# A fused two-layer kernel on eight cores: one block for cross attention and recurrence, bf16 bias rows, a new order at the back, and the input gate's product on DVE

## Chip, cores and metric

One Trainium2 chip, eight cores, each with its own eighth of the batch (8 of 64 sequences). All cores run the same program and exchange nothing. The metric is the device time of the slowest core, in microseconds (us).

## What is computed

Two layers, each with a residual for every part. Per core the activations are 512 rows of 128 numbers (8 sequences of 64 positions).

```python
x = x + L0_xattn(layernorm(x), ctx, ctx)        # one head of 128, softmax((q k)/32) v
x = x + L0_attn(layernorm(x))                   # three gated recurrent layers (RG-LRU)
x = x + L0_ffn(layernorm(x))                    # 8 experts, each takes its 16 best rows of a sequence
x = x + L1_xattn(ctx, ctx, layernorm(x), mask)  # 16 heads of 8
x = x + L1_attn(layernorm(x))                   # projection, conv of 4 taps, diagonal SSM, + its own input
x = x + L1_ffn(layernorm(x))                    # 8 experts, all computed, weighted by a top-2 softmax
# one recurrent layer of L0_attn:
x_conv = cb + sum(xp[:, k:k + Lx, :] * cw[:, k] for k in range(4))
r_t, i_t = sigmoid(x_conv @ wrw.T + wrb), sigmoid(x_conv @ wiw.T + wib)
a_t = a_base ** (8.0 * r_t)
b_t = sqrt(clip(1.0 - a_t * a_t, 1e-06)) * (i_t * x_conv)
h = scan(a_t, b_t);  out = rmsnorm(h @ wow.T, nw)
```

## The kernel before

The 512 rows of a core are four tiles of 128 rows; two tiles are a half. Nearly everything is done per half (u = 0, 1), so that one half's work can fill the other's waits. The program has four blocks, one after the other, with every engine's instructions written per block:

- **a, cross attention of layer 0** (`stage_cross0`, L223 on). It issues nearly all input transfers (x, the context, the packed weights in three cuts, the experts' weights) from SP, and three of them from ACT. Its order is written by hand, half 0 then half 1 for each step: normalise, transpose (L293), keys (L297), queries (L300), then for both halves the scores (L308), the row maximum (L406), the exponentials (L351), transposes (L314), the products with the context (L322) and the sum into x (L418).
- **b, recurrence** (`stage_recurrence`, L530). Its order on every engine comes from `recurrence_order` (L471) and `schedule` (L422), a planner that gives each task an engine, a length and its needs, and always takes the task that can start first. A layer of a half is: four taps on DVE (L728, L735), two gate products on PE (L602), the two sigmoids as exp, ln, exp on ACT (L640, L645, L649), `a2` (L652), `left` on DVE (L724), `ln` and `root` on ACT, `loga` (L713), `sum` (a scan, L718), `step` (L721), `decay` on ACT (L661), `ix` on GpSimd (the input gate times the convolved input, L701), `drive` (L742), `scan` (L746), the output product on PE (L613), square, mean (L618), logvar, rs, and `norm` (L750). PE's waits are filled with matmuls of bf16 ones and zeros into a bank that nobody reads (`keep_warm`, L460, "warmers").
- **c, experts of layer 0** (`stage_experts0`, L761): routing by a top-16 search on DVE, then eight experts, whose products keep PE dense.
- **d, the back** (`stage_back`, L1232): cross attention with 16 heads, the SSM, and the eight experts of layer 1, ordered by `back_order` (L1125) and `plan` (L1073). `EARLIER` (L1109) is a table of numbers per half that is added to a task's rank. Sixteen units k run energy (L1370, L1376), `top` (L1681), `prob` (L1553), `probT` (L1385), copies, and `attend` (L1398). The SSM part of a half has three bias products that start a PSUM bank: `xp_bias` and `c_bias` (L1428, two fp32 products of 256 columns each) and `o_bias` (L1463, one of 256). The experts part has `up` (L1504 to L1506, twelve products), `gelu` (L1611) and `down` (L1519, eight products of 128 columns).

Every layernorm has the same three steps: statistics on DVE (`row_stats`, L178 to L183), the reciprocal root on GpSimd (`row_rstd`, L187: add, then power), and scaling on DVE (L198).

At the end of a block all engines meet; then `give_back` (L64) clears the block's semaphores from GpSimd, and all engines meet a second time before the next block starts:

```python
    def give_back():
        nc.clear_and_free_semaphores(taken)
        nc.all_engine_barrier()
```

ACT holds one set of function tables at a time. Blocks a and b use one that has exp and ln. c loads one for silu (L934). d loads one with exp and tanh at its start (L1531), and one with gelu and tanh after the last `prob` (L1535).

Of the kernel before, what the change touches and what calls it, by code (L numbers as in the profile page):

```python
# [35 lines left out]
LAYERS, TAPS = 3, 4  # L36
E0, CAP, I0 = 8, S // 8 * 2, 512
# [22 lines left out]
def semaphores(nc, ctx, prefix):  # L60

    taken = []

    def give_back():  # L64
        nc.clear_and_free_semaphores(taken)
        nc.all_engine_barrier()  # L66

    ctx.callback(give_back)

    def sem(name):  # L70
        taken.append(nc.alloc_semaphore(prefix + name))
# [18 lines left out]
class Chip:  # L90


    def __init__(self, nc, ctx):
        self.nc = nc

# [11 lines left out]
        self.neghalf = sb("neghalf", [P, TILES])  # L107
# [79 lines left out]
def row_rstd(chip, steps, mv, ve, rstd, u, rstd_ready):  # L187
# [18 lines left out]
def norm_rstd(chip, pool, steps, u, mv_ready, rstd_ready):  # L206
    pool.wait_ge(mv_ready, u + 1)
    row_rstd(chip, steps, chip.mv, chip.ve, chip.rstd, u, rstd_ready)
# [14 lines left out]
def stage_cross0(chip, a):  # L223
# [3 lines left out]
    WARM = 10  # L227
    W_CUT = [0, AT["bk"][1], AT["router0"][1], PACKED]
    with ExitStack() as ctx:
# [17 lines left out]
        bank_xq = banks("xq", [P, 2, HALF])  # L247
        bank_k = banks("k", [P, HB * KV])
        bank_s = banks("s", [P, TPH, KV])
        bank_po = banks("po", [P, 2, HALF])  # L250
        made, zeroed, owned = sem("made"), sem("zeroed"), sem("owned")
        xT_ps, xT_sb, q_ps, q_sb, k_ps, k_sb = (sem(n) for n in ("xT_ps", "xT_sb", "q_ps", "q_sb", "k_ps", "k_sb"))
        scores, top_ready, prob_sb, probT_ps, probT_sb, o_ps = (
            sem(n) for n in ("scores", "top", "prob_sb", "probT_ps", "probT_sb", "o_ps"))
        bq_ready, rate_e, rate_l = (sem(n) for n in ("bq", "rate_e", "rate_l"))
        mv_ready, rstd_ready, xn_ready = sem("mv"), sem("rstd"), sem("xn")
        dve_steps, pool_steps = sem("dve"), sem("pool")
        block = ctx.enter_context(nc.Block())
        both = range(HALVES)

        @block.sync
        def _(sp):
# [14 lines left out]
            sp.wait_ge(zeroed, 4)  # L277
            for t in range(TPH):
                sp.dma_start(chip.b_out[0:1, t, :], a["b_out"]).then_inc(chip.bias_in, 16)
                sp.dma_start(chip.b2[E1 * t:E1 * t + E1, t, :], a["b2"]).then_inc(chip.bias_in, 16)  # L280
            sp.dma_start(chip.rb_row[0:1, :], a["router_b"]).then_inc(chip.bias_in, 16)
            sp.dma_start(chip.bias_row[0:1, :], a["bias_row"]).then_inc(chip.bias_in, 16)

        @block.tensor
        def _(pe):

            pe.wait_ge(made, 5)
            for _ in range(WARM):
                nc.tensor.matmul(bank_po[0][:, 0, 0:P], chip.ones[:], chip.ones[:], start=True, stop=True)
# [1600 lines left out]
```

## Time and profile before

| | us |
|---|---|
| median of 3 runs | 238.49 |
| lowest, highest | 238.08, 240.5 |
| the profiled execution, slowest core | 237.24 |
| its span (first to last instruction, core 7) | 235.5 |
| spans of the eight cores | 230.9 to 235.5 |
| PE busy | 205.6 (87%) |
| DVE busy | 133.0 (56%) |
| ACT busy | 120.4 (51%) |
| GpSimd busy | 39.6 (17%) |

The span runs from a core's first to its last instruction; the device time has 1.7 us more around it. Times in rows are us from the span's start. PE's work after 30 us holds many warmers, so a busy PE is not by itself a PE that anyone waits for: what a change is worth is read from who waits for whom in each stretch.

### The profile page before, as it was taken

How to read it: one execution, taken by the hardware profiler on the slowest of the kernel's cores; microseconds unless marked ns; L12 is line 12 of the kernel's file. 1: busy time of each engine (PE TensorE's matmuls, PEld its weight loads, DVE VectorE, ACT ScalarE, POOL GpSimd, SP SyncE). 2: the span in 40 equal slices, each digit the busy share in tenths (PEclk: the TensorE clock that was granted, in tenths of full speed). 3: DMA queues.
4: the chain of work that ended last, by engine and by line, in shares of the span. 5: the costliest groups of instructions: out<-in, count | busy, mean ns of one | idle time of the engine just before them, and what ended most of it. 6: DMA issues, size and time to landing. Idle time of an engine off the chain costs nothing.

```text
span 235.5 us, 4046 instructions; the slowest of 8 cores (230.9 to 235.5 us)
## 1 busy us (share of the span) xinstructions
PE 205.6 (87%) x1449; PEld 165.7 (70%) x1449; DVE 133.0 (56%) x408; ACT 120.4 (51%) x323; POOL 39.6 (17%) x94
## 2 busy tenths in 40 slices
PE   6582599997828899996999999999999999999993
PEld 6251345444416399983688998797789999999992
DVE  1636568988644635225667387865867464436312
ACT  2350295968524133323698474670656555555650
POOL 2704020111131260002109611001300001000000
PEclk9957579999995799999999999997999999999998
DMA  6999999600000000000000000000000000000000
GB/s 138 275 331 340 344 342 352 238 0 0 0 4 0 0 1 3 0 0 3 0 4 0 3 0 0 3 1 0 3 0 0 3 1 0 25 1 3 0 0 22
DMA packets 2923, 14.38 MB, mean 61 GB/s; under 512 B 325, under 2 KB 1623, under 8 KB 2136
## 3 DMA queue, kind: packets, MB, share of 16 engines
q1 hardware_dynamic: 2344, 13.26, 17.1%
q10 hardware_dynamic: 560, 0.87, 1.5%
q8 instruction: 11, 0.18, 0.3%
q14 instruction: 8, 0.07, 0.1%
HBM read 13.87 MB, written 0.26 MB: 60 GB/s over the span
## 4 chain that ended last, share of the span: by engine, by line
PE 45%; ACT 5%; DVE 1%; issue 1%; POOL 0%; DVEq 0%; ACTq 0%; POOLq 0%
PE d_bk L1519 12%; PE d_bk L1398 5%; PE d_bk L463 4%; PE d_bk L1504 3%; PE d_bk L1456 3%; PE d_bk L1506 3%; PE d_bk L1505 3%; PE d_bk L1385 2%; PE d_bk L1376 2%; ACT d_prob L1553 2%; ACT d_h L1611 2%; PE d_bk L1428 2%; PE d_bk L1469 1%; ACT c_qd L1545 1%; PE d_bk L1434 1%
## 5 line engine op out<-in xcount | busy, mean ns | idle before, releaser
L1611 ACT ACTIVATE d_h<-d_bk,c_w 128x256 f32<-128x256 f32 x64 | 25.1, 477 | 20.9 <-PE d_bk L1506 20.9
L1519 PE MATMUL d_bk<-c_w,d_h 128*128 128x128 f32 x256 | 30.3, 275 | 0.1
L1519 PEld LDWEIGHTS d_bk<-c_w,d_h 128*128 128x128 f32 x256 | 29.5, 192 | 0.7 <-ACT d_h L1611 0.6
L463 PE MATMUL b_warm<-c_ident_b 128*128 128x512 bf16 x89 | 23.6, 389 | 0.0
L1504 PE MATMUL d_bk<-d_fT_hi,c_w_hi 128*128 128x256 f32 x64 | 19.6, 306 | 0.9 <-ACT d_h L1611 0.9
L1553 ACT ACTIVATE d_prob<-d_bk,d_negtop 128x128 f32<-128x128 f32 x64 | 17.9, 383 | 4.4 <-DVE d_negtop L1681 4.4
L1506 PE MATMUL d_bk<-d_fT_hi,d_w_lo 128*128 128x256 f32 x64 | 18.0, 281 | 0.0
L1505 PE MATMUL d_bk<-d_fT_lo,c_w_hi 128*128 128x256 f32 x64 | 17.9, 280 | 0.0
L463 PE MATMUL d_bk<-c_ident_b 128*128 128x512 bf16 x54 | 15.3, 393 | 1.4 <-PEq L66 1.4
L1398 PEld LDWEIGHTS d_bk<-c_v,d_probT 128*128 128x128 f32 x128 | 15.9, 193 | 0.9 <-ACT d_probT L1560 0.7
L1398 PE MATMUL d_bk<-c_v,d_probT 128*128 128x18 f32 x128 | 15.9, 258 | 0.1
L1785 DVE SCALAR_TENSOR_TENSOR c_x<-d_bk,d_comb,c_x 128x128 f32<-128x128 f32 x32 | 9.7, 345 | 10.7 <-PE d_bk L1519 10.7
L463 PEld LDWEIGHTS b_warm<-c_ident_b 128*128 128x128 bf16 x89 | 9.0, 101 | 9.1 <-issue 1.3
L1504 PEld LDWEIGHTS d_bk<-d_fT_hi,c_w_hi 128*128 128x128 f32 x64 | 12.1, 189 | 2.3 <-issue 2.0
L1681 DVE TENSOR_REDUCE d_negtop<-d_bk 128x4 f32<-128x512 f32 x16 | 10.4, 685 | 5.0 <-PE d_bk L1376 4.9
L1064 DVE TENSOR_TENSOR c_h<-c_silu,c_u 128x512 f32<-128x512 f32 x8 | 5.5, 688 | 13.4 <-PE c_u L895 13.2
L1505 PEld LDWEIGHTS d_bk<-d_fT_lo,c_w_hi 128*128 128x128 f32 x64 | 12.1, 189 | 0.1
L1506 PEld LDWEIGHTS d_bk<-d_fT_hi,d_w_lo 128*128 128x128 f32 x64 | 12.1, 188 | 0.0
L1643 POOL TENSOR_TENSOR d_w_lo<-c_w,c_w_hi 128x512 fp32r<-128x512 f32 x8 | 9.9, 1261 | 11.0 <-DVE c_qd L1677 11.0
L1744 DVE CAST d_fT_hi<-d_fT_e 128x256 fp32r<-128x256 f32 x16 | 4.7, 291 | 11.2 <-ACT d_fT_e L1596 10.3
L701 POOL TENSOR_TENSOR b_g<-b_sig,b_xc 128x256 f32<-128x256 f32 x6 | 4.8, 803 | 32.7 <-ACT b_sig L649 32.7
L1631 POOL TENSOR_SCALAR d_ve<-c_mv 128x2 f32<-128x2 f32 x4 | 0.8, 191 | 54.9 <-DVE c_mv L183 54.9
(290 smaller groups left out, 448.1 us busy)
## 6 DMA issues: line engine op xcount, KB each, us to landing
c_w<-ffn_w SPq DMA_DIRECT2D x2, 2048.0 KB, 19.9
c_gate<-ffn_gate SPq DMA_DIRECT2D x1, 2048.0 KB, 28.0
c_up<-ffn_up SPq DMA_DIRECT2D x1, 2048.0 KB, 33.7
c_down<-ffn_down SPq DMA_DIRECT2D x1, 2048.0 KB, 38.4
c_w<-pack SPq DMA_DIRECT2D x1, 1223.0 KB, 12.6
c_w<-pack ACTq DMA_DIRECT2D x1, 594.0 KB, 9.0
c_ctx_t<-ctxT SPq DMA_DIRECT2D x2, 256.0 KB, 6.4
c_ctx_n<-ctx SPq DMA_DIRECT2D x1, 512.0 KB, 10.5
```

Source lines behind the costliest of these rows:

```text
L463: nc.tensor.matmul(bank[:].rearrange("p (i k) -> p i k", k=P), eye, eye.unsqueeze(1).broadcast_to([P, 4, P]), start=True, stop=True)
L1398: last = nc.tensor.matmul(bank_o[:, cols:cols + 2 * VW], probT[:, k % 2, i * P:(i + 1) * P], chip.v[:, b, h0:h0 + 2, :].rearrange("p h f - ...
L1456: last = nc.tensor.matmul(pair(bank)[:, f, :], chip.weight(w)[:, i * CH + f * P:i * CH + (f + 1) * P], xc[:, u, i, :], start=(bank is bank ...
L1504: nc.tensor.matmul(bank, chip.w1_hi[:, e, inner], fT_hi[:, i % 2, :], start=True, stop=False)
L1505: nc.tensor.matmul(bank, chip.w1_hi[:, e, inner], fT_lo[:, i % 2, :], start=False, stop=False)
L1506: last = nc.tensor.matmul(bank, w1_lo[:, e, inner], fT_hi[:, i % 2, :], start=False, stop=True)
L1519: last = nc.tensor.matmul(bank_y[i % 2][:, t * D:(t + 1) * D], h[:, i % 2, m, t * P:(t + 1) * P], chip.w2[:, e * M + m, :], start=(m == 0) ...
L1553: last = nc.scalar.activation(prob[:, k % 2, i, :], bank_e[k % 4][:, i * KV:(i + 1) * KV], ACT.Exp, bias=negtop[:, k, i:i + 1])
L1611: nc.scalar.activation(h[:, i % 2, m, :], pair(bank_h[m // 2])[:, m % 2, :], ACT.Gelu, bias=chip.weight("b1")[:, e * M + m:e * M + m + 1]) ...
L1643: nc.gpsimd.tensor_tensor(w1_lo[:, k, :], chip.w1[:, k, :], chip.w1_hi[:, k, :].bitcast(F32), ALU.subtract).then_inc(w1_ready, 1)
L1681: nc.vector.tensor_reduce(negtop[:, k, :], bank_e[k % 4][:].rearrange("p (i k) -> p i k", k=KV), AX_X, ALU.max, negate=True).then_inc(negt ...
L1785: last = nc.vector.scalar_tensor_tensor(row, bank_y[i % 2][:, t * D:(t + 1) * D], comb_w[:, u, at:at + 1], row, ALU.mult, ALU.add)
```

## The change

1. **One block for a and b.** `stage_cross0` and `stage_recurrence` become `stage_front`. `front_order` plans all of it, cross attention too, with `plan` and a table `EARLIER_FRONT`. The halves are the streams. Warmers now start right after the first constants, also between the steps of cross attention.
2. **Semaphores.** A block's semaphores are cleared by GpSimd at the start of the next block (`give_back(1)`), while the other engines go on; the second meeting after each block is gone, but for the one at the very end.
3. **Reciprocal root on ACT** in the norms ahead of a, b, c and the first one of d: ln, then exp with scale -0.5. The three in the SSM and the last experts stay on GpSimd. For it, c loads the table set with ln and exp at its end; d loads none at its start.
4. **`ix` on DVE** in place of GpSimd.
5. **Bias rows in bf16.** The input bias, the `c` bias and the output bias are one row, split on GpSimd in block c into three bf16 parts (value, rest, rest of the rest) on rows 0, 32 and 64 of one tile, so that one bf16 product with ones sums them. `xp_bias`, `c_bias`, `o_bias` use it.
6. **Back order.** New lengths (bias 0.24 and 0.12, gelu 1.56), new lags and a new `EARLIER` change the order at the back.
7. **DMAs.** The middle cut of the packed weights moves from ACT's queue to SP's, behind the context; the bias row is loaded three times, the separate output bias not at all.

```diff
-        nc.gpsimd.tensor_tensor(g[:, cols[u]], sig[:, 1, cols[u]], xc[:, cols[u]], ALU.mult).then_inc(ix_ready[u], 1)
+        nc.vector.tensor_tensor(gated[:, c], sig[:, 1, c], xc[:, c], ALU.mult).then_inc(ix_ready[u], 1)
...
-    steps.done(nc.gpsimd.tensor_tensor(ve[:, w], mv[:, w, 1], chip.eps[:, w], ALU.add))
-    nc.gpsimd.tensor_tensor(rstd[:, w], ve[:, w], chip.neghalf[:, w], ALU.pow).then_inc(rstd_ready, 1)
+    steps.done(nc.scalar.activation(chip.ve[:, w], chip.mv[:, w, 1], ACT.Ln, bias=chip.eps[:, 0:1]))
+    nc.scalar.activation(chip.rstd[:, w], chip.ve[:, w], ACT.Exp, scale=-0.5).then_inc(rstd_ready, 1)
...
+class Semaphores:
+    def give_back(self, keep):
+        while len(self.stages) > keep:
+            self.nc.clear_and_free_semaphores(self.stages.pop(0))
...
+            def split_biases():
+                pool.wait_ge(chip.bias_in, 16 * (TPH + 1 + len(BIAS_ROWS)))
+                steps.done(nc.gpsimd.tensor_scalar(whole[rows, CH:2 * CH], whole[rows, CH:2 * CH], 2.0, None, ALU.mult))
+                steps.done(nc.gpsimd.tensor_copy(chip.bias_b[:], whole[:]))
+                steps.done(nc.gpsimd.tensor_tensor(whole[rows, :], whole[rows, :], chip.bias_b[rows, :], ALU.subtract))
+                steps.done(nc.gpsimd.tensor_copy(rest_b[rows, :], whole[rows, :]))
+                steps.done(nc.gpsimd.tensor_tensor(whole[rows, :], whole[rows, :], rest_b[rows, :], ALU.subtract))
+                steps.done(nc.gpsimd.tensor_copy(chip.bias_b[below, :], rest_b[below, :]))
+                steps.done(nc.gpsimd.tensor_copy(chip.bias_b[last, :], whole[last, :]))
...
-                        nc.tensor.matmul(pair(bank_pc)[:, c, :], chip.bias_row[:, first + c * P:first + (c + 1) * P],
-                                         chip.ones[:].unsqueeze(1).broadcast_to([P, 2, P]), start=(c == 0), stop=False,
+                        nc.tensor.matmul(pair(bank_pc)[:, c, :], chip.bias_b[:, first + c * P:first + (c + 1) * P],
+                                         chip.ones_b[:].unsqueeze(1).broadcast_to([P, 2, P]), start=(c == 0), stop=False,
...
-            act.preload_act_table_set("exp_and_others")
...
+            act.preload_act_table_set("natural_log_exp_and_others")
...
-EARLIER = ({"down": -50, "drive": 165, "energy": -74, "up": -48},
+EARLIER = ({"down": -16, "drive_c": -23, "energy": -45, "gates": -87, "table": -155, "weightsT": -87, "x_e": 6},
```

PE at the very start, before. L289 are warmers of fp32 ones, `a_xq` holds the transposed rows and the queries, `a_k` the keys, `a_s` the scores.

```order
L289 MATMUL a_po<-c_ones 128x128 x10
L293 MATMUL a_xq<-c_ident,c_xn 128x128 x2
L297 MATMUL a_k<-c_ctx_t,c_w 128x512
L300 MATMUL a_xq<-a_xT,c_w 128x256
L293 MATMUL a_xq<-c_ident,c_xn 128x128 x2
L297 MATMUL a_k<-c_ctx_t,c_w 128x512
L300 MATMUL a_xq<-a_xT,c_w 128x256
L308 MATMUL a_s<-a_kT,a_qT 64x128 x8
```

The same place now: L268 are warmers, L467 keys, L462 transposes, L472 queries, L480 scores (every bank is called `a_bk`).

```order
L268 MATMUL a_bk<-c_ident_b 128x512 x10
L467 MATMUL a_bk<-c_ctx_t,c_w 128x512
L462 MATMUL a_bk<-c_ident,c_xn 128x128 x2
L467 MATMUL a_bk<-c_ctx_t,c_w 128x512
L472 MATMUL a_bk<-a_xT,c_w 128x256
L462 MATMUL a_bk<-c_ident,c_xn 128x128 x2
L268 MATMUL a_bk<-c_ident_b 128x512 x2
L480 MATMUL a_bk<-a_kT,a_qT 64x128 x4
L472 MATMUL a_bk<-a_xT,c_w 128x256
```

Half 0's scores (four products) moved ahead of half 1's queries, and both keys products moved ahead of half 0's queries.

DVE between the first and the second recurrent layer, before: `norm` of half 0 (L750), its four taps (L728, L735), then the same of half 1.

```order
L750 SCALAR_TENSOR_TENSOR b_hT<-b_y,c_w,b_sig 128x256
L728 TENSOR_SCALAR b_xc<-b_hT,c_w 128x256
L735 SCALAR_TENSOR_TENSOR b_xc<-b_hT,c_w,b_xc 128x4x63
L735 SCALAR_TENSOR_TENSOR b_xc<-b_hT,c_w,b_xc 128x4x62
L735 SCALAR_TENSOR_TENSOR b_xc<-b_hT,c_w,b_xc 128x4x61
L750 SCALAR_TENSOR_TENSOR b_hT<-b_y,c_w,b_sig 128x256
```

The same place now (L746 is `norm`, L721 and L728 the taps).

```order
L746 SCALAR_TENSOR_TENSOR a_hT<-a_bk,c_w,a_sig 128x256
L721 TENSOR_SCALAR a_xc<-a_hT,c_w 128x256
L728 SCALAR_TENSOR_TENSOR a_xc<-a_hT,c_w,a_xc 128x4x63
L746 SCALAR_TENSOR_TENSOR a_hT<-a_bk,c_w,a_sig 128x256
L728 SCALAR_TENSOR_TENSOR a_xc<-a_hT,c_w,a_xc 128x4x62
L721 TENSOR_SCALAR a_xc<-a_hT,c_w 128x256
L728 SCALAR_TENSOR_TENSOR a_xc<-a_hT,c_w,a_xc 128x4x61
```

Two instructions of half 1 now stand between the taps of half 0.

ACT at the back, half 0's SSM part, now: `prob` (L1533), the gates' tanh (L1555), the tanh after the conv (L1561). Before, no table load stood here.

```order
L1551 ACTIVATE d_xp<-d_bk 128x512
L1540 ACTIVATE d_probT<-d_bk 128x512
L1533 ACTIVATE d_prob<-d_bk,d_negtop 128x128 x4
L1555 ACT_TABLE_LOAD
L1555 ACTIVATE d_gate<-d_bk,c_half_b 128x256 x2
L1561 ACTIVATE d_xg<-d_xc 128x256 x2
```

A load of the set with exp and tanh stands ahead of the first tanh; the one at the start of d (L1531) is gone, and one stands at the end of c.

## Rows read from the trace of the kernel before

**Rows 1.** Spans and clock by core: us from first to last instruction, mean granted clock

```profile
core 1: 232.4 us, clock 0.955
core 7: 235.5 us, clock 0.931
```

**Rows 2.** Core 7, busy PE, PEld, DVE, ACT, POOL, PE clock, DMA share, GB/s

```profile
180.00:200.00 20.00, 19.85 (x157) 19.17 (x157) 10.96 (x34) 10.10 (x26) 1.01 (x2) 1.00 0.01 1
```

**Rows 3.** Core 1, the same columns, around the two block borders

```profile
20.00:28.00 8.00, 3.69 (x10) 2.47 (x11) 4.50 (x14) 1.81 (x5) 1.34 (x3) 0.52 0.99 335
...
69.00:76.00 7.00, 6.13 (x23) 3.98 (x24) 3.65 (x22) 3.34 (x5) 0.69 (x1) 0.50 0.00 0
```

**Rows 4.** Timeline of core 7, DVE at the block borders: start, us, instruction, idle before

```profile
20.05 0.48 DVE L178 BATCH_NORM_STATS2 c_stats<-c_x 128x6 f32<-128x128 f32 x2 [0.87 <-PEq L66]
...
24.02 0.41 DVE L728 TENSOR_SCALAR b_xc<-b_hT,c_w 128x256 f32<-128x256 f32 x1 [0.52 <-ACT b_hT L635]
...
66.52 0.42 DVE L758 TENSOR_TENSOR c_x<-b_c,c_x 128x256 f32<-128x256 f32 x1 [0.53 <-PE b_c L623]
...
68.43 0.49 DVE L178 BATCH_NORM_STATS2 c_stats<-c_x 128x6 f32<-128x128 f32 x2 [1.48 <-PEq L66]
...
109.60 0.49 DVE L178 BATCH_NORM_STATS2 c_stats<-c_x 128x6 f32<-128x128 f32 x2 [0.93 <-PEq L66]
```

**Rows 5.** Core 7, the meeting at the end of block b (source L536)

```profile
L536 POOLq EVENT_SEMAPHORE  x2: 17/17/17, 67.0 to 67.1; - x2
```

**Rows 6.** Timeline of core 7, half 0's queries and the scores of both halves

```profile
8.62 0.47 ACT L342 ACTIVATE a_qT<-a_xq,a_bq 128x256 f32<-128x256 f32 x1
...
12.59 1.98 PE L308 MATMUL a_s<-a_kT,a_qT 128*64 128x128 f32 x16
```

**Rows 7.** Timeline of core 0, PE, the same scores

```profile
11.39 1.44 PE L308 MATMUL a_s<-a_kT,a_qT 128*64 128x128 f32 x16
```

**Rows 8.** Timeline of core 1, DVE, first tap and last add of block b

```profile
22.58 0.41 DVE L728 TENSOR_SCALAR b_xc<-b_hT,c_w 128x256 f32<-128x256 f32 x1 [0.52 <-ACT b_hT L635]
...
65.00 0.42 DVE L758 TENSOR_TENSOR c_x<-b_c,c_x 128x256 f32<-128x256 f32 x1 [0.53 <-PE b_c L623]
```

**Rows 9.** Core 7 by source, ns min/median/max: `step` on DVE, `ix` on GpSimd

```profile
L721 DVE TENSOR_TENSOR b_decay<-b_run x6: 411/821/952, 31.2 to 59.7; 128x256 f32<-128x256 f32 x6
...
L701 POOL TENSOR_TENSOR b_g<-b_sig,b_xc x6: 724/778/930, 31.9 to 59.5; 128x256 f32<-128x256 f32 x6
```

**Rows 10.** Timeline of core 7: first norm of d, and a small ACT step in block a

```profile
13.07 0.20 ACT L345 ACTIVATE c_rate<-c_w 128x3 f32<-128x3 f32 x1
...
110.86 0.69 POOL L191 TENSOR_TENSOR c_rstd<-c_ve,c_neghalf 128x2 f32<-128x2 f32 x1
...
111.58 0.60 DVE L198 TENSOR_SCALAR c_xn<-c_x,c_mv,c_rstd 128x128 f32<-128x128 f32 x2 [0.43 <-POOL c_rstd L191]
```

**Rows 11.** Timeline of core 7, ACT: two table loads, what follows one

```profile
74.87 1.28 ACT L934 ACT_TABLE_LOAD   x1
...
76.17 1.06 ACT L935 ACTIVATE c_v<-c_ctx_n 128x1024 f32<-128x1024 f32 x1
...
109.57 1.28 ACT L1531 ACT_TABLE_LOAD   x1 [2.61 <-PEq L66]
```

**Rows 12.** Core 7, chain that ended last: start, us, engine, line, count

```profile
165.63 1.51 PE d_bk L463 x7
...
173.74 0.95 PE d_bk L1428 x4
...
188.06 0.43 PE d_bk L1463 x2
```

**Rows 13.** Timeline of core 7, PE: warmers at the lower clock, first `up`

```profile
30.68 1.81 PE L463 MATMUL b_warm<-c_ident_b 128*128 128x512 bf16 x4
...
167.34 0.37 PE L1504 MATMUL d_bk<-d_fT_hi,c_w_hi 128*128 128x256 f32 x1
...
168.84 0.38 PE L1338 MATMUL d_bk<-c_ident,d_xi 128*128 128x128 f32 x2
```

More of the change, by code:

```diff
@@ L36 @@
 LAYERS, TAPS = 3, 4
+BIAS_ROWS = (0, 32, 64)
 E0, CAP, I0 = 8, S // 8 * 2, 512
@@ L220, in norm_both, with plan, way_of @@
         norm_rows(chip, dve, u, rstd_ready, xn_ready)
-def stage_cross0(chip, a):
+def plan(tasks, earlier, lags=None):
+    HOP = 0.17
+    lag = lambda name, other: (lags or {}).get((name[0], other[0]), HOP)
+    after = {name: [] for name in tasks}
+    for name, (_, _, needs) in tasks.items():
+        for other in needs:
+            after[other].append(name)
+    way = {}
+    def way_of(name):
+        if name not in way:
+            way[name] = tasks[name][1] + max((way_of(other) + lag(other, name) for other in after[name]), default=0.0)
+        return way[name]
+    for name in reversed(list(tasks)):
+        way_of(name)
+    rank = {name: -1000.0 if name[0] == "warm" else way[name] + earlier(name) for name in tasks}
+    end, free, order = {}, {}, []
+    waiting = list(tasks)
+    while waiting:
+        starts = {}
+        for name in waiting:
+            engine, _, needs = tasks[name]
+            if all(other in end for other in needs):
+                starts[name] = max([free.get(engine, 0.0)] + [end[other] + lag(name, other) for other in needs])
+        soonest = min(starts.values())
+        name = max((n for n in starts if starts[n] <= soonest + 0.02), key=lambda n: rank[n])
+        engine, length, _ = tasks[name]
+        free[engine] = end[name] = starts[name] + length
+        order.append(name)
+        waiting.remove(name)
+    return order
@@ L258, in stage_cross0 @@
+        chip.sems.give_back(1)
         block = ctx.enter_context(nc.Block())
-        both = range(HALVES)
         @block.sync
@@ L927, in _ @@
         def _(act):
+            steps = Steps(act, act_steps)
+            for u in range(HALVES):
+                norm_rstd(chip, act, steps, u, mv_ready, rstd_ready)
             for u in range(HALVES):
@@ L968, in _ @@
             nc.gpsimd.memset(fresh[:].rearrange("p (b s) -> p b s", s=S)[:, :, 0], 0.0).then_inc(const, 1)
-            for u in range(HALVES):
-                norm_rstd(chip, pool, steps, u, mv_ready, rstd_ready)
+            steps = Steps(pool, pool_steps)
+            def split_biases():
+                below, last = (slice(row, row + 1) for row in BIAS_ROWS[1:])
+                rows = slice(0, BIAS_ROWS[-1] + 1)
+                whole = chip.bias_row
+                pool.wait_ge(chip.bias_in, 16 * (TPH + 1 + len(BIAS_ROWS)))
[6 more added lines that the diff above has]
+                steps.done(nc.gpsimd.tensor_copy(chip.bias_b[last, :], whole[last, :]))
             def round_weights(experts):
@@ L1217, in back_order @@
             add("up", u, "PE", 1.42, ("x_lo", u, e), earlier("gelu", 1) or ("attend", UNITS - 3), earlier("down", 2), e=e)
-            add("gelu", u, "ACT", 1.48, ("up", u, e), earlier("down", 2), ("table", 0), e=e)
+            add("gelu", u, "ACT", 1.56, ("up", u, e), earlier("down", 2), ("table", 0), e=e)
             add("down", u, "PE", 1.8, ("gelu", u, e), earlier("answers", 2), ("attend", UNITS - 1), e=e)
```

786 lines of the change are left out of this document (365 added, 421 removed).

## The prediction

> **What bounds the kernel now.** I read the cores first. Core 7 sets the time; core 1 has the same program 3.1 us shorter at a higher mean clock [rows 1]. So sums go by core 7, and a difference from core 1 tells what PE's clock cost. Then the busy time by stretch: in the back PE is busy 19.85 of 20 us and DVE and ACT about half [rows 2]. There, only what leaves PE's row, or what PE waits for, counts. The blocks ahead are another matter. In the recurrence PE's row is filled with warmers, and the time is a chain through DVE, ACT and PE; the reader should look at what a step waits for, not at busy shares. Last I read the timeline at the borders, which cuts the kernel in pieces: block b's first statistics at 20.05, first tap 24.02, last add 66.52, block c's statistics 68.43, block d's 109.60 [rows 4], first `up` 167.34 [rows 13]. First tap to last add is 42.50 on core 7 and 42.42 on core 1 [rows 4, 8]: the chain, not the core, sets this piece. The profiled execution is 237.24 (1.7 around its span); the median of the runs stands 1.25 above that.
>
> **Front, up to the first tap: 24.02 to 19.5.**
> - Half 0's queries are in SBUF at 8.62 + 0.47 = 9.09, but its scores start at 12.59 [rows 6], behind half 1's keys and queries in PE's row. In the new order they stand ahead of half 1's queries; the start becomes 9.09 plus about 0.5 of handover, 9.6: -3.0. Two steps of half 1 that now stand in between give back 0.6 (a transpose and a copy of about 0.3 each, my estimate from such steps of the rows).
> - The border a to b: DVE waited 0.87 at it [rows 4]. It goes: -0.9.
> - The reciprocal root: in block d GpSimd's power starts at 110.86, takes 0.69, and DVE scales at 111.58, after 0.43 of waiting for it [rows 10]; with the add ahead of it about 1.0 in all. Two ACT steps of this size are 0.20 each [rows 10]: -0.5 a norm if nobody waits in ACT's row. One in this piece on the path: -0.45.
> - PE's clock. Core 7's sixteen score products took 1.98, core 0's 1.44 [rows 6, 7], and core 1's clock from 20 to 28 us is 0.52 of full, so mostly the lower level, 1.2 GHz, after a stretch in which PE had nothing to do across the border [rows 3]. Warmers between the steps and no border take this away: -0.8 here.
>
> Sum -4.55: 19.5. If the new wait is the context of half 1 instead (its keys now stand ahead of half 0's queries on PE, and all of PE's row is queued behind them), it is up to 1.7 later; if half 1's steps fit in the gaps, 0.6 earlier.
>
> **Recurrence: 42.5 to 44.3.** Four terms.
> - The halves now run side by side. Before, DVE did half 0's four taps in a row; now two instructions of half 1, about 0.41 each, stand between them, and the same holds on ACT. That costs half 0 0.8 to 1.0 a layer and gives half 1 as much. The end is set by the later half, so the price is between 0 and 2.2 a layer (the five DVE steps of 0.41 of the other half). I take 1.0, as the row of DVE shows it: +3.0 over three layers.
> - `ix`: GpSimd's takes 778 ns median, and beside it DVE's `step` takes 821, against 411 at least [rows 9]. With `ix` on DVE the two no longer run against each other. Six times (0.82 - 0.41) is 2.5; less than half of it lies on the path of the later half: -1.0.
> - `ix` takes 0.42 in DVE's row (the size of `step` alone), six times 2.5; it mostly falls where DVE waits for ACT's `root`: +0.5. Bounds of both terms together: -2.5 to +2.5.
> - Core 1's PE is busy 3.69 of 8 us at clock 0.52 [rows 3]; at 2.4 GHz this would be 1.85, and a third of the difference lies on the path: -0.7.
>
> Then the last add ends at 19.5 + 44.3 + 0.4 = 64.2, against 66.94: -2.7 for the whole front.
>
> **Borders.** The first meeting ends block b at 67.1 on GpSimd [rows 5], but DVE starts block c at 68.43 [rows 4]: clearing the semaphores and the second meeting, 1.2 once 0.1 is kept. It goes: -1.2. At c to d DVE waited 0.93 [rows 4], of which the second meeting is 0.6: -0.6. GpSimd clears in its own time; nothing waits for it there.
>
> **Block c: -0.8.** The reciprocal root of the first norm -0.5; the second half's, partly hidden, -0.3. The clock stays low from 69 to 76 (0.50, [rows 3]), since PE still stands idle through the last adds and the one meeting; I give nothing for it. Splitting the bias on GpSimd and the table load at the end have cover (GpSimd works little there, and ACT is done before PE's last `down`). Bounds: -2.5 (full clock) to +0.5.
>
> **Block d up to the first `up`.** Reciprocal root -0.45. The bias rows: a `c` bias pair in fp32 takes 0.95, an output bias 0.43 [rows 12]; in bf16, where 512 columns of a warmer are 1.51/7 = 0.22, they are 0.22 and 0.11. But PE fills this stretch with warmers (seven, 1.51, [rows 12]), so the gain is covered: -0.2. The table load: before, ACT loaded at 109.57, inside an idle time of 2.61 [rows 11], free. Now a load of 1.28 stands ahead of half 0's gate tanh, in the middle of ACT's busiest stretch, and `prob` of the heads is behind it in ACT's row, with `attend` on PE waiting: about half lands, +0.6 (0 to +1.6). New order: +0.1. Together +0.05. At a switch the next ACT instruction starts 0.02 after the load ends [rows 11], and the load itself is all that I count. The Trainium skill ("ScalarE: Activation LUTs", What ACT_TABLE_LOAD costs) has a drain of some 1.38 us beside the 1.28 of the load; by that the switch would cost up to 1.4 more in this block. The trace agrees with the 1.28.
>
> **After the first `up`: -1.5.** Here PE is the bound [rows 2]. Half 1's `c` bias (0.95, at 173.74) and output bias (0.43, at 188.06) are on the chain [rows 12]: -0.65 and -0.32. The two transposes of half 1 at 168.84 (0.22 of PE's row, [rows 13]) and two warmers behind them (0.43) now stand ahead of the first `up`: -0.65, less 0.1 because PE waited there for the first gelu anyway. The last 50 us are the same instructions in the same order. Bounds -0.9 to -2.1.
>
> **Sum on the profiled execution:** -2.7 -1.2 -0.8 -0.6 +0.05 -1.5 = -6.8, so 237.24 - 6.8 = 230.4; plus the 1.25 by which the median stands higher: **231.7**.
>
> **Rivals.**
> - Side by side is dear: 2.2 a layer in place of 1.0, as DVE's five steps of the other half all land on the later one. +3.6: 235.3. For it: DVE is what the chain passes through, and `ix` adds to it. Against it: before, too, the halves shared DVE, in blocks.
> - The back's order and its table load land in full: 1.28 plus a `prob` that comes late for all sixteen units, +2.0: 233.7. For it: PE has little slack in the back. Against: seven warmers in a row still stand ahead of the first `up` [rows 12].
> - More is gained: half 1's steps fit in the gaps, first tap at 18.9, 0.5 a layer, and block c keeps the higher clock: -3.1: 228.6. Against: the bounds of three terms must meet.
> - Slower: PE falls to 1.2 GHz in the front. 137 warmers now stand there in PE's row ahead of real products (89 before), and each is 0.45 at the lower clock (four took 1.81, [rows 13]) and 0.22 at the full one; a chain whose PE steps double and wait for a warmer loses some 0.35 us per us of it. The change's 6.8 is gone after about 19 us of lower clock, and it is slower by 1% after about 26: then 241 or more. For it: every core had such stretches before [rows 3], and context and weights arrive in the same time. Against: they came after PE stood idle at a border, and that border goes.
>
> **How the numbers follow.** The forecast 0.55 (231.7), side by side dear 0.17 (235.3), back order 0.13 (233.7), more gained 0.10 (228.6), lower clock 0.05 (241). The range takes the forecast's own bounds and the first three rivals but for their tails: 228.0 to 237.0. What a measurement of this kernel can tell from no change is about 1%, 236.1 to 240.9. Faster by more: the forecast, more gained, back order, and over half of the dear case, 0.84; within 1%: the rest of it and a mild loss of clock, 0.11; slower 0.05.
>
> **What would show each step.** Right: DVE's first tap near 19.5 and last add near 64 (the dear case has 67 or more); half 0's scores near 9.6; the granted clock 1.00 from 20 to 28; `step` near 0.41 in all six places; statistics of block c within 0.8 of the last add's end; the output of the new load, ACT's first tanh, with PE's wait for `prob` behind it under 1 us; first `up` 57 to 58 after block d's statistics; from there to the last add 62.7 in place of 64.2. The prediction is wrong if the front still ends after 66, if the first tap waits for the context's landing, or if the time from the first `up` on is unchanged. PE's clock at its lower level anywhere between 12 and 60 us would say that warmers did not do what the sum takes from them.

## The result, and the profile after

The changed kernel takes 230.73 us (median of 4 runs), the kernel before beside it 238.32: a ratio of 0.967, 95% interval 0.961 to 0.972. That is 3.3% faster. One of the four runs (234.62) was in the chip's slower state, and the ratio leaves it out. The forecast was 231.7. The profiled execution took 230.35 with a span of 228.5, against 237.24 and 235.5.

The cores come first, as they did before [rows 1]. Core 7 is the slowest again, but only 1.4 us behind core 1, and its mean clock is now that of core 1.

```profile
core 1: 227.1 us, clock 0.976
core 7: 228.5 us, clock 0.975
```

The next rows are DVE's timeline of core 7, the marks that answer to [rows 4]: half 0's scaling at the start, first tap, last add, the statistics of blocks c and d, the last answers.

```profile
8.84 0.48 DVE L184 BATCH_NORM_STATS2 c_stats<-c_x 128x6 f32<-128x128 f32 x2 [3.13 <-DMA c_x<-x]
...
9.59 1.28 DVE L205 TENSOR_SCALAR c_xn<-c_x,c_mv,c_rstd 128x128 f32<-128x128 f32 x4
...
21.55 0.41 DVE L721 TENSOR_SCALAR a_xc<-a_hT,c_w 128x256 f32<-128x256 f32 x1 [0.28 <-ACT a_hT L567]
...
65.14 0.42 DVE L754 TENSOR_TENSOR c_x<-a_bk,c_x 128x256 f32<-128x256 f32 x1 [0.20 <-PE a_bk L524]
65.88 0.49 DVE L184 BATCH_NORM_STATS2 c_stats<-c_x 128x6 f32<-128x128 f32 x2 [0.31 <-PEq L367]
...
105.85 0.49 DVE L184 BATCH_NORM_STATS2 c_stats<-c_x 128x6 f32<-128x128 f32 x2 [0.31 <-PEq L766]
...
224.49 0.61 DVE L1762 SCALAR_TENSOR_TENSOR c_x<-d_bk,d_comb,c_x 128x128 f32<-128x128 f32 x2 [1.18 <-PE d_bk L1496]
```

The wait at both borders is 0.31 where it was 1.48 and 0.93. The first row holds a surprise: DVE waits 3.13 us for the x of half 1, and the scaling of half 0 (the first of the four in `c_xn`) stands behind it. PE on core 7, half 0's scores and the first `up`:

```profile
12.71 0.66 PE L480 MATMUL a_bk<-a_kT,a_qT 128*64 128x128 f32 x8
...
162.34 0.36 PE L1481 MATMUL d_bk<-d_fT_hi,c_w_hi 128*128 128x256 f32 x1
```

Between these marks the kernel is cut into the same pieces on every core. In us, core 7 and core 1 (which had no drop of the clock in block d before):

| piece | forecast, change | core 7 before | after | core 1 before | after |
|---|---|---|---|---|---|
| start to first tap | -4.5 | 24.02 | 21.55 | 22.58 | 19.75 |
| first tap to last add | +1.8 | 42.50 | 43.59 | 42.42 | 43.60 |
| last add to statistics of c | -1.2 | 1.91 | 0.74 | 1.91 | 0.73 |
| statistics of c to those of d | -1.4 | 41.17 | 39.97 | 41.18 | 40.26 |
| those of d to first `up` | +0.05 | 57.74 | 56.49 | 56.17 | 56.52 |
| first `up` to last answers | -1.5 | 64.18 | 62.15 | 64.21 | 62.17 |
| sum | -6.75 | 231.52 | 224.49 | 228.47 | 223.03 |

The second and last pieces agree within 0.02 among all eight cores of the changed kernel. That makes the pieces a finer measure than the total, and the experiments are read by them. A piece on a core whose clock fell within it is named.

The windows that answer to [rows 3], core 1: the clock from 20 to 28 is at the upper level, the one from 69 to 76 is not.

```profile
20.00:28.00 8.00, 7.68 (x36) 3.78 (x34) 6.83 (x18) 5.47 (x17) 0.00 (x0) 1.00 1.00 333
69.00:76.00 7.00, 6.70 (x19) 2.53 (x19) 4.88 (x27) 2.57 (x3) 0.00 (x0) 0.50 0.00 1
```

`step` and `ix` by source on core 7, as [rows 9]: both on DVE, neither ever slow.

```profile
L712 DVE TENSOR_TENSOR a_decay<-a_run x6: 400/418/426, 28.2 to 58.2; 128x256 f32<-128x256 f32 x6
...
L734 DVE TENSOR_TENSOR a_gated<-a_sig,a_xc x6: 398/419/426, 26.9 to 58.5; 128x256 f32<-128x256 f32 x6
```

ACT on core 1, the new root at block d's start and the new table load ahead of the gates' tanh [rows 10, 11]:

```profile
105.21 0.30 ACT L197 ACTIVATE c_ve<-c_mv,c_eps 128x2 f32<-128x2 f32 x1 [1.58 <-DVE c_mv L189]
105.53 0.20 ACT L198 ACTIVATE c_rstd<-c_ve 128x2 f32<-128x2 f32 x1
...
140.39 1.28 ACT L1555 ACT_TABLE_LOAD   x1
141.68 0.47 ACT L1555 ACTIVATE d_gate<-d_bk,c_half_b 128x256 f32<-128x256 f32 x1
```

PE on core 7, half 1's `c` bias and output bias, as [rows 12]. What they take of PE's row is read from the start of the next product there: 169.00 and 179.72, so 0.22 and 0.11.

```profile
168.78 0.39 PE L1405 MATMUL d_bk<-c_ones_b,c_bias_b 128*128 128x256 bf16 x2
...
179.61 0.27 PE L1440 MATMUL d_bk<-c_bias_b,c_ones_b 128*128 128x256 bf16 x1
```

### The profile page after: what moved, and what is told of

Same layout as the page of the kernel before. It is cut to its first block, busy times and chain, and to the rows that moved or that the text cites. A ratio compares the mean times of both kernels' runs of the same rounds, so it can differ in the third digit from the quotient of the medians.

```text
span 228.5 us, 4096 instructions; the slowest of 8 cores (226.4 to 228.5 us)
## 1 busy us (share of the span) xinstructions
PE 205.3 (90%) x1473; PEld 160.1 (70%) x1473; DVE 132.5 (58%) x413; ACT 123.2 (54%) x340; POOL 34.7 (15%) x78
## 3 DMA queue, kind: packets, MB, share of 16 engines
q1 hardware_dynamic: 2488, 13.87, 18.9%
## 4 chain that ended last, share of the span: by engine, by line
PE 44%; ACT 6%; DVE 2%; issue 1%; DVEq 0%; ACTq 0%
PE d_bk L1496 13%; PE d_bk L1375 5%; PE d_bk L268 4%; PE d_bk L1481 4%; PE d_bk L1433 3%; PE d_bk L1483 3%; PE d_bk L1482 3%; ACT d_prob L1533 2%; PE d_bk L1362 2%; PE d_bk L1353 2%; ACT d_h L1591 1%; ACT c_qd L1525 1%; PE d_bk L1446 1%; PE d_bk L1411 1%; PE d_bk L1347 1%
## 5 line engine op out<-in xcount | busy, mean ns | idle before, releaser
L268 PE MATMUL a_bk<-c_ident_b 128*128 128x512 bf16 x137 | 34.9, 393 | 2.4 <-POOL c_ident_b L629 2.4
L268 PEld LDWEIGHTS a_bk<-c_ident_b 128*128 128x128 bf16 x137 | 13.6, 101 | 16.7 <-POOL c_ident_b L629 2.4
L1533 ACT ACTIVATE d_prob<-d_bk,d_negtop 128x128 f32<-128x128 f32 x64 | 17.9, 383 | 4.0 <-DVE d_negtop L1658 4.0
L268 PE MATMUL d_bk<-c_ident_b 128*128 128x512 bf16 x60 | 16.6, 379 | 0.8 <-PEq L766 0.8
L1362 PE MATMUL d_bk<-c_ident,d_prob 128*128 128x128 f32 x64 | 9.8, 278 | 0.0
L892 PE MATMUL c_g<-c_xe,c_gate 128*128 128x128 f32 x64 | 8.5, 276 | 0.9 <-DVE c_xe L1042 0.9
```

The lines of the kernel that those rows point to most:

```text
L268: nc.tensor.matmul(bank[:].rearrange("p (i k) -> p i k", k=P), eye, eye.unsqueeze(1).broadcast_to([P, 4, P]), start=True, stop=True)
L1362: last = nc.tensor.transpose(bank_e[k % 4][:, i * P:(i + 1) * P], prob[:, k % 2, i, :], chip.ident[:])
L1533: last = nc.scalar.activation(prob[:, k % 2, i, :], bank_e[k % 4][:, i * KV:(i + 1) * KV], ACT.Exp, bias=negtop[:, k, i:i + 1])
```

## The experiments

All start from the changed kernel. Theory: the pieces moved for the reasons in the prediction's sum. The rivals: the order of the halves, the GpSimd product, the table load and the bias rows each have another size than forecast, and the errors cancel.

### The recurrence: the order and the product apart

`ix_pool` puts the input gate's product back on GpSimd, in the same order:

```diff
-                    nc.vector.tensor_tensor(gated[:, c], sig[:, 1, c], xc[:, c], ALU.mult).then_inc(ix_ready[u], 1)
...
+            for what, u, *rest in ORDER:
+                if what == "ix":
...
+                    nc.gpsimd.tensor_tensor(gated[:, c], sig[:, 1, c], xc[:, c], ALU.mult).then_inc(ix_ready[u], 1)
```

> The changed kernel with the input gate's product `ix` back on GpSimd, in the same planned order; nothing else. Measured by the piece from DVE's first tap to the last add of the recurrence, 43.60 us on all cores of the changed kernel. By the prediction's terms (contention gone -1.0, `ix` in DVE's row +0.5) this undoes a gain of 0.5: 44.1, with `step` back at about 0.82 us where it meets `ix`. Rival: the new order counts on a short `ix`, so that the slower product (0.78 in place of 0.42) and the slowed `step` (+0.41) both land once a layer: +2.3, 45.9. Second rival: `ix` costs more in DVE's row than it frees, and the piece gets shorter, 43.0 or less.

First tap to last add: 44.77 to 44.82 on the cores with an undisturbed clock, so +1.2; the forecast's terms said 0.5, the rival 2.3. On four others it was 46.0 to 47.5, and there PE's clock fell within the piece: 0.72 and 0.59 from 44 to 48 us on cores 4 and 7, 0.58 and 0.66 from 60 to 64 on cores 1 and 3. No core of the changed kernel had such a drop up to 64 us, so on half of the cores the piece was 2.4 to 3.9 longer; that the slower product brought the drops on is likely, from one run. The mechanism was not the forecast one either. The rows group DVE's instructions of core 0 by what they waited for:

```profile
L744 DVE TENSOR_TENSOR a_drive<-a_a,a_gated 128x256 f32<-128x256 f32 x6 | 3.3, 564 | 2.0 <-POOL a_gated L662 2.0
```

`drive` waited 2.0 us in all, in three of its six places, for GpSimd's product, and `step` stayed at 0.42 (0.43 at most). In this order `ix` and `step` do not meet; a late `ix` is what costs.

`old_layers` keeps `ix` on DVE and takes the order of layers 1 and 2 from the kernel before:

```diff
+LATER = [('norm', 0, 0), ('warm', 1021), ('warm', 1022), ('tap0', 0, 1), ('tap1', 0, 1), ('warm', 1023), ('logvar', 1, 0),
+         ('warm', 1024), ('tap2', 0, 1), ('warm', 1025), ('rs', 1, 0), ('warm', 1026), ('tap3', 0, 1), ('warm', 1027),
...
     ORDER = front_order()
+    ORDER = ORDER[:ORDER.index(("norm", 0, 0))] + LATER
```

> The changed kernel, but from the first `norm` of layer 0 on the steps of layers 1 and 2 stand in the order of the kernel before (half 0 ahead, half 1 behind it), `ix` stays on DVE. In the traces a layer from `norm` to `norm` took 14.4 us after the change and 11.7 to 13.3 before. Theory A, the side-by-side order is what costs: first tap to last add falls from 43.60 by 2.7 to about 40.9. Theory B, `ix` in DVE's row is what costs: it stays at 43.0 or above.

> As old_layers, with `ix` on GpSimd too, so that layers 1 and 2 are those of the kernel before in full. Both theories: first tap to last add about 40.9, since a layer took 12.5 on the mean in this form. Theory A has old_layers within 0.5 of it, theory B has old_layers 2 or more above it.

`old_layers`: 41.46 to 41.53 on all eight cores, 2.1 shorter. With GpSimd's product as well: 42.31 to 42.36. So the side-by-side order of layers 1 and 2 costs 2.13, or 1.07 a layer. That is theory A in its direction, though it expected 2.7. `ix` on DVE gains 0.85 in the old order. Here the contention that [rows 9] suggested is there: with `ix` on GpSimd `step` takes 0.68 at the median and up to 0.95 on core 1, with `ix` on DVE 0.42. The `norm` steps of half 1 that end layers 1 and 2 on core 1's DVE, first of the changed kernel, then of `old_layers`, show it as 14.37 against 13.04 for layer 2; the rest of the 2.1 lies ahead of them:

```profile
47.97 0.48 DVE L746 SCALAR_TENSOR_TENSOR a_hT<-a_bk,c_w,a_sig 128x256 f32<-128x256 f32 x1
...
62.34 0.48 DVE L749 SCALAR_TENSOR_TENSOR a_xc<-a_bk,c_both_nw,a_sig 128x256 f32<-128x256 f32 x1 [0.33 <-ACT a_sig L607]
```

```profile
47.29 0.48 DVE L777 SCALAR_TENSOR_TENSOR a_hT<-a_bk,c_w,a_sig 128x256 f32<-128x256 f32 x1 [0.21 <-ACT a_sig L638]
...
60.33 0.48 DVE L780 SCALAR_TENSOR_TENSOR a_xc<-a_bk,c_both_nw,a_sig 128x256 f32<-128x256 f32 x1 [1.55 <-ACT a_sig L638]
```

On core 1 the sum closes within 0.07: 42.42 before; 42.33 with layers 1 and 2 as before but the first layer in the new block; 41.47 with `ix` on DVE; 43.60 with the halves side by side.

### The bias rows

`fp32_bias` has the three products in fp32 from one fp32 row, without the split on GpSimd:

```diff
-                        nc.tensor.matmul(pair(bank_pc)[:, c, :], chip.bias_b[:, first + c * P:first + (c + 1) * P],
-                                         chip.ones_b[:].unsqueeze(1).broadcast_to([P, 2, P]), start=(c == 0), stop=False,
+                        nc.tensor.matmul(pair(bank_pc)[:, c, :], chip.bias_row[:, first + c * P:first + (c + 1) * P],
+                                         chip.ones[:].unsqueeze(1).broadcast_to([P, 2, P]), start=(c == 0), stop=False,
```

> The changed kernel with the three bias products in fp32 again from one fp32 row (rows 32 and 64 of the tile zeroed, no split on GpSimd), same order. The stretch from the first `up` to the last answers was 64.18 before and 62.15 after. By the prediction the bias is 0.97 of it: 63.1. Rival: the gain is from the order (transposes and warmers ahead of the first `up`), and the stretch stays at 62.2 to 62.4. Block d up to the first `up`, 56.50 now: 56.7 by the prediction, up to 57.8 if no warmer gives way. Block c within 0.2 of 39.5 to 40.3 if the split on GpSimd was hidden.

After the first `up`: 63.11 to 63.14 on all cores, +0.96, the forecast's 0.97. Up to the first `up`: 57.90 to 57.96 on six cores (two more had a drop of the clock and 61.0), +1.42, where the forecast had 0.2. The split is hidden: block c took 39.4 to 40.3, as with it.

### Table load and order in block d

`table_start` loads the set at block d's start and has the roots of d's first norm on GpSimd. `old_back` takes the whole order of block d from the kernel before. `old_back_table_start` does both.

```diff
-            act.preload_act_table_set("natural_log_exp_and_others")
...
             steps = Steps(act, act_steps)
+            act.preload_act_table_set("exp_and_others")
...
+                if what == "d_rstd":
...
+                    nc.gpsimd.tensor_tensor(chip.rstd[:, w], chip.ve[:, w], neghalf2[:, 0, w], ALU.pow).then_inc(rstd_ready[st][u], 1)
```

```diff
-    ORDER = back_order()
+    ORDER = BACK
```

> The changed kernel with the set that has exp and tanh loaded at the start of block d again and none at the end of block c; for that the reciprocal roots of block d's first norm go back to GpSimd. No load stands ahead of the gates' tanh. Block d's statistics to the first `up`, 56.50 now. The prediction took +0.6 for the load and -0.45 for the root on ACT: 56.35. If the load lands in full: 56.50 - 1.28 + 0.45 = 55.7. If the load is hidden and the new order is what costs: 56.95. The stretch after the first `up` stays 62.15 in each case.

> The changed kernel with every engine's steps in block d in the order of the kernel before; bf16 bias rows, roots on ACT and the load ahead of the gates' tanh stay. The fp32 bias rows in the new order gave 57.92 up to the first `up`, against 56.16 in the old order, so order, load and root together cost 1.76 there. If the order is most of it, this run comes to 55.5 or less up to the first `up`; if the load is most of it, 56.3 to 56.8. After the first `up`: 64.18 - 0.96 = 63.2 if the transposes and warmers are a gain of the order as the prediction has it (62.15 if they were covered).

> Both at once: block d as before but for the bf16 bias rows. Up to the first `up` this is 56.16 less what the bias rows give in the old order: 56.0 by the prediction (0.2), 54.8 if they give as much as in the new order (1.4). Its difference from old_back is what load and root do in the old order (load in full: -0.8; hidden: +0.45). After the first `up` as old_back.

The table also has PE's busy time and the number of warmers in the first piece:

| block d, cores with an undisturbed clock | up to first `up` | PE busy | warmers | from there |
|---|---|---|---|---|
| before (fp32, old order, load at start) | 56.16 | 55.55 | 51 | 64.18 |
| `old_back_table_start` (bf16) | 55.58 | 53.87 | 51 | 63.12 |
| `old_back` (and root on ACT, load inside) | 55.03 | 53.88 | 51 | 63.12 |
| changed kernel (and new order) | 56.50 | 55.68 | 59 | 62.15 |
| `table_start` | 56.92 | 55.68 | 59 | 62.16 |
| `fp32_bias` | 57.92 | 57.44 | 59 | 63.11 |

Load and root move together in these runs: with both moved to where the changed kernel has them the piece is 0.42 shorter in the new order and 0.55 in the old one. The root alone is read from DVE's rows. The scaling of half 0 starts 2.02 after the first statistics in `old_back_table_start` (core 0), and 1.46 after them in the changed kernel (core 7, statistics at 105.85):

```profile
105.46 0.49 DVE L184 BATCH_NORM_STATS2 c_stats<-c_x 128x6 f32<-128x128 f32 x2 [0.31 <-PEq L766]
...
107.48 0.60 DVE L205 TENSOR_SCALAR c_xn<-c_x,c_mv,c_rstd 128x128 f32<-128x128 f32 x2 [0.47 <-POOL c_rstd L1661]
```

```profile
107.31 1.28 DVE L205 TENSOR_SCALAR c_xn<-c_x,c_mv,c_rstd 128x128 f32<-128x128 f32 x4
```

That is 0.56 for the root, so the load costs about 0.1 in the new order and nothing in the old one. What costs is the new order, +1.47 up to the first `up`, of which -0.97 comes back behind it: 0.5 slower in all on a core at full clock. The table shows where it goes. PE has eight warmers (0.22 each) and two transposes of half 1 (0.22 together) more in its row ahead of the first `up`; it is busy 1.80 longer and waits 0.33 less. Two of the eight warmers come from behind the first `up`, where three became one. No run takes the other six out, so that the warmers are the price is read from these sums and not tried.

The same columns show how much of the bias rows is covered. In the old order bf16 takes 1.68 of PE's busy time, but PE then waits 1.1 longer, and 0.58 is left. In the new order it takes 1.76 and PE waits only 0.34 longer: 1.42.

That is not the whole of it. `old_back_table_start` had one core of eight at full clock through block d (its 55.58 is that core's), `old_back` three, the kernel before six. The changed kernel had all eight; its order in nine further runs with bf16 bias rows (all but the two above and `fp32_bias`) had 64 of 72 cores undisturbed. The stretch from 128 to 136 us shows such a drop, `old_back` on core 3 and then on core 6:

```profile
128.00:136.00 8.00, 7.96 (x78) 7.30 (x78) 6.48 (x20) 5.83 (x19) 2.15 (x6) 1.00 0.00 0
```

```profile
128.00:136.00 8.00, 8.00 (x56) 6.78 (x55) 3.75 (x9) 2.48 (x10) 0.00 (x0) 0.57 0.00 0
```

Core 6 took 60.25 for the piece where core 3 took 55.04, and the slowest core sets the time. The kernel before, with the same order as `old_back`, had fewer drops. Whether the new order avoids them by itself, by its eight warmers more for example, or only had luck in these runs is open; no run here tells it.

### The borders

`meetings` puts the second meeting of all engines back at both borders:

```diff
         chip.sems.give_back(1)
+        nc.all_engine_barrier()
```

> The changed kernel with the second meeting of all engines put back behind the clearing of the semaphores, at the ends of the front and of block c. By the prediction: last add to block c's statistics 0.73 + 1.2 = 1.9, and block c's piece 0.6 longer (40.1 to 40.9). Rival: the clearing itself was the wait and the meeting is cheap, so that either piece grows by 0.3 at most, since GpSimd still clears first in both.

Last add to block c's statistics: 1.80 on all cores, +1.07. Block c with the border to d: 40.1 to 40.9 in place of 39.5 to 40.3, so +0.6. Both are close to the forecast's 1.2 and 0.6, and the rival (the clearing alone) falls.

### The start and the clock in the front

`half0_first` lets half 0 go ahead of half 1 up to its scores:

```diff
+    move(("a_norm", 0), ("a_stats", 1))
+    for name in (("a_k", 1), ("a_kT", 1), ("a_x", 1), ("a_xT", 1), ("a_q", 1), ("a_qT", 1)):
+        move(name, ("a_top", 0))
```

> The changed kernel with half 0 first at the very start: on DVE half 0's rows are scaled ahead of half 1's statistics, on PE and ACT half 1's keys, transposes and queries stand behind half 0's scores. The prediction had half 0's scores at 9.6; the changed kernel has them at 10.90 on core 1 and 12.71 on core 7. If these steps of half 1 are what held them, the scores start at 9.6 to 10.0 on cores with early transfers and DVE's first tap comes about 1 us earlier (18.7 in place of 19.8). If the landing of x or of the context holds them, nothing moves on core 1. The piece from first tap to last add then grows by what half 1 is later (0.9 of keys), so that the last add moves by less than 0.5 in either case.

Half 0's scores start at 9.68 on core 1, the forecast's 9.6; the changed kernel has 10.90 there. But the first tap comes at 20.76, 1.0 later than in the changed kernel, since half 1's three copies now stand ahead of half 0's `prob` in ACT's row. The row maximum was there at 10.8; `prob` starts at 13.67 (ACT, core 1):

```profile
9.15 0.48 ACT L561 ACTIVATE a_qT<-a_bk,a_bq 128x256 f32<-128x256 f32 x1 [0.85 <-PE a_bk L480]
11.48 0.69 ACT L557 ACTIVATE a_kT<-a_bk,c_w 128x512 f32<-128x512 f32 x1 [1.86 <-PE a_bk L475]
12.07 0.38 ACT L553 ACTIVATE a_xT<-a_bk 128x256 f32<-128x256 f32 x1
13.30 0.47 ACT L561 ACTIVATE a_qT<-a_bk,a_bq 128x256 f32<-128x256 f32 x1 [0.85 <-PE a_bk L480]
13.67 0.36 ACT L570 ACTIVATE a_prob<-a_bk,a_top 128x128 f32<-128x128 f32 x1
```

In the changed kernel one of these copies stands there too: the row maximum is done at 12.03, and `prob` starts at 12.66 behind half 1's queries. So the experiment shows what held the scores, and not what an order would give that also lets half 0's `prob` pass. On cores 6 and 7 the scores took 1.12 in place of 0.66, and the first tap came at 25.10 and 23.61; whether the order brought that on is open. The expectation that the last add stays within 0.5 missed as well: 64.37, +1.0.

`no_early_warm` drops the 29 warmers of the cross attention:

```diff
     ORDER = front_order()
+    start = ORDER.index(("in", 0))
+    ORDER = [name for at, name in enumerate(ORDER) if name[0] != "warm" or at > start]
```

> The changed kernel without the 29 warmers that stand ahead of half 0's last transposes of the cross attention; the others stay. By the prediction PE's clock then falls to its lower level somewhere between 12 and 28 us, as before the change (0.52 from 20 to 28 on core 1), and the last add comes 1.5 later (0.8 + 0.7): 64.9 on core 1 in place of 63.35. Rival: the idle PE at the border of the two blocks did it, and the border is gone: the clock stays at 1.00 and the last add within 0.3.

On cores 0 and 6 the clock stayed up and the last add came at 63.84 and 63.72. On core 4 it came at 64.54, and on the five others at 65.6 to 66.0, 2.2 to 2.6 later than the 63.4 of the changed kernel's cores with an early x. Core 1, from 20 to 28 us:

```profile
20.00:28.00 8.00, 7.38 (x28) 3.96 (x29) 5.83 (x19) 3.69 (x12) 0.00 (x0) 0.79 0.98 338
```

So it does not take a border: with idle time between the steps of the cross attention the clock fell too, on six of eight cores, and on five of them it cost more than the 1.5 of the forecast.

### Block c, and a faster kernel

The clock still fell in block c. `c_warm` puts ten warmers at its start; `old_layers_c_warm` about doubles those in the search as well (3, 6, 3 become 6, 13, 5) and has the layers of `old_layers`:

```diff
+            for _ in range(10):
+                keep_warm(nc, chip, bank_y[1])
             for u in range(HALVES):
                 pe.wait_ge(xn_ready, u + 1)
...
-            for _ in range(6):
+            for _ in range(13):
                 keep_warm(nc, chip, bank_y[1])
             pe.wait_ge(key_ready, 1)
```

> The changed kernel with ten warmers at the start of block c, ahead of the transposes of its normalised rows. PE has stood idle there for 2.86 us, and core 1's clock is 0.50 from 68 to 76. If the idle time brings the clock down, it now stays at 1.00, and block c (40.26 on core 1, 39.5 to 40.3 on all) gets shorter by 1.0 to 1.5: two transposes of 0.69 each at 0.44, eight router products of 1.85 at 0.9, and the warmers and gathers behind them. Rival: the meeting ahead of it is idle time enough, the clock falls all the same, and block c is 0.1 to 0.5 longer for warmers in the way.

> Two edits that show in pieces apart. Layers 1 and 2 in the order of the kernel before with `ix` on DVE (old_layers): first tap to last add 41.5 again. And block c with ten warmers at its start, 6, 13 and 5 in place of 3, 6 and 3 in the search for the rows: c_warm moved the drop of PE's clock from 66 to about 75 on five cores and took it away on three, where PE stood idle between warmers for 0.8 and 1.7 us. If those idle stretches are what brings the clock down, all cores now have block c at 38.9 to 39.3. If the clock falls all the same, 19 to 24 warmers at the lower clock stand in the way and block c takes 42 or more on the cores where it does. Total: the changed kernel's median less 2.1, some 228.5, in the bad case for block c about 230.

`c_warm` is a miss with a lesson. Block c took 38.9 to 40.1 on four cores and 41.6 to 41.7 on the other four. Only core 6 kept the upper level throughout; cores 0, 4 and 7 still had a drop between 68 and 76 us, and on the other four it was put off to about 75, as the windows of core 1 show. At the upper level the warmers take half as long, PE is idle sooner (0.77 and 1.72 us between its work on core 1), and the products of the experts meet the lower clock in place of the search.

```profile
64.00:72.00 8.00, 6.43 (x36) 3.40 (x34) 5.58 (x37) 4.35 (x9) 0.72 (x6) 1.00 0.00 0
72.00:80.00 8.00, 5.47 (x31) 4.58 (x32) 2.75 (x10) 0.97 (x2) 5.07 (x6) 0.67 0.00 1
```

The same windows of `old_layers_c_warm`:

```profile
64.00:72.00 8.00, 7.32 (x41) 3.95 (x40) 5.12 (x31) 3.49 (x6) 0.00 (x0) 1.00 0.00 1
72.00:80.00 8.00, 7.09 (x66) 6.28 (x64) 2.94 (x7) 2.39 (x4) 6.76 (x7) 1.00 0.01 2
```

PE is busy 14.4 of 16 us in place of 11.9, and block c takes 38.87 to 38.90 on all eight cores. First tap to last add is 41.46 to 41.48. The kernel takes 227.69 us (6 runs) beside 238.04 of the kernel before: ratio 0.955, interval 0.951 to 0.959. That is 4.5% faster than the kernel before, where the changed kernel is 3.3% faster; these two were not run beside each other.

## Where the prediction was right, and where its steps failed

The time came out 1.0 below the forecast, inside the range. Most of this 1.0 is the last term of the sum. For the profiled execution the forecast was 230.4, and it took 230.35; but the sum then adds 1.25 by which the median stands higher, and here it stood 0.38 higher. Under the 230.4 several sizes were wrong and cancelled, and that is luck. On core 7 the start came out 2.0 above its term, the recurrence 0.7 below, block d 1.3 below and the last piece 0.5 below.

- **Up to the first tap: wrong by 2.0.** The step that failed is "half 0's scores at 9.6". It priced two steps of half 1 in between at 0.6. The order has three things of half 1 ahead of them: its statistics on DVE (so half 0 waits for half 1's x, 3.13 us on core 7), its keys on PE, and their copy on ACT. The scores came at 10.90 on core 1 and 12.71 on core 7, there no earlier than before [rows 6]. `half0_first` has them at 9.68 on core 1. The warning in the prediction named the context as the wait that could replace the old one; on core 7 it was x. Behind the scores the terms held: from half 0's row maximum (13.76 before, 13.42 after) to the first tap core 7 took 10.26 and then 8.13, -2.13, where border, root and clock have -2.15. On core 1 it was -1.15 (9.29 and 8.14).
- **Recurrence: +1.8 forecast, +1.1 to +1.2 found.** The price of the side-by-side order was right for a layer, 1.07 measured against 1.0. What failed is that it was taken for three layers. In the first layer the halves had stood side by side before the change too: half 1's first tap came 0.68 behind half 0's (23.26 after 22.58 on core 1). For that layer, with its clock term, the sum had +0.3, and -0.1 came (42.33 against 42.42). The clock is at the upper level now, but half 1's first tap starts 2.46 behind half 0's (22.21 after 19.75); that this later start eats the clock's gain is argued, no run shows it. `ix` on DVE gains 0.85 to 1.2, where the sum had 0.5, and in the new order not by the contention that [rows 9] suggested but because `drive` no longer waits for it.
- **Borders and roots: close.** -1.17 at b to c against -1.2; `meetings` gives +1.07 and +0.6; the root at block d is 0.56 in DVE's rows against the 0.45 taken.
- **Block c: about right** with the border behind it on core 7 (-1.20 against -1.4), less on core 1 (-0.92). Giving nothing for the low clock was right for the change; how much lay there (0.6 to 1.4 a core, 38.88 against 39.5 to 40.3), the last experiment shows.
- **Block d up to the first `up`: near on core 1 (+0.35 against +0.05), three terms wrong.** The bias rows are worth 1.42 in this order and 0.58 in the old one, not 0.2: the prediction took the seven warmers just ahead of the first `up` for cover, but warmers have a fixed place in PE's row and give no room, and only where PE waits anyway is a gain covered. The load costs 0 to 0.1, not 0.6. The new order costs 1.47, not 0.1; by PE's busy time this is mostly its eight warmers more. On core 7 a drop of the clock that the kernel before had (57.74 in place of 56.16 [rows 4, 13]) was gone as well, 1.58 that was in no term; without it the total would have been near 232.3, by the estimate 230.73 + 1.58.
- **The rule on the switch of tables.** ACT's row shows 1.28 for the load and the next ACT instruction 0.01 after its end. The Trainium skill ("ScalarE: Activation LUTs", What ACT_TABLE_LOAD costs) has a drain beside it. If that drain fell here it was hidden with the load: moving the load into the block cost 0.1 at most in either order.
- **After the first `up`: -2.03 against -1.5.** The bias is 0.96 in the new order (0.97 forecast) and 1.06 in the old one; its rows give 0.73 and 0.32, where the sum has 0.65 for the first. The order gives 0.97 more, not 0.55. The transposes and warmers that moved ahead of the first `up` are 0.65 of it in full; where the other 0.3 comes from no run shows.
- **The rivals.** Side by side at 2.2 a layer fell with 1.07. Of the one on the back, the order did cost (0.5 in all at full clock) and the load did not. More gained did not come: the first tap was at 21.55, not 18.9, and block c had the lower clock. The one on the slower side did not come: the clock was 1.00 from 8 to 60 us on cores 0, 1 and 7. `no_early_warm` shows its ground from the other side: in the front the clock fell where warmers were missing.

## What to carry to other kernels

Cut a program at marks that each core passes and compare the pieces core by core; they agree to 0.02 us where totals differ by 2, and errors that cancel in the sum become visible. Whether a gain on an engine is covered has to be read from how long that engine waits in the piece. Idle products are no slack: they stand in the row like any other, and in a piece where PE waits less than 1 us of 56 more of them make it longer. Where they are to fill a wait they must be counted at the full clock, here 0.22 us each and not 0.45: what fills a wait at half clock leaves it open once it works.

## What the runs showed of the hardware

- TensorE's granted clock was at its lower level, 1.2 GHz, for a stretch after PE had waits of 0.8 to 2.9 us between its work, and not only after a border. In block c of `c_warm` the same instructions had it fall on seven cores and stay up on one; with 12 warmers more, in `old_layers_c_warm`, it stayed up on all eight.
- It also fell on single cores in block d with PE busy 8.00 of 8 us (0.57 from 128 to 136), for which no row shows a reason. Such drops cost 0.7 to 5.2 us on that core, and with eight cores the slowest sets the time.
- A product of 0.80 us on GpSimd in place of 0.42 on DVE cost 1.2 us over three layers in one order and 0.85 in another: an engine that is busy 17% of the span can still be the late one.
